# Sixteen-head attention: two fp16 terms on array halves, three PSUM banks each for scores and maxima, one straight plan

## The diff under test

- q and k are two fp16 terms; three products are stacked, 48 rows (50 with the maximum's two). Two heads share the 128 partitions, one from row 0 and one from row 64, so a matmul uses one half of the array's rows. A second factor of 64 (LIFT) scales the small terms.
- Scores and maxima alternate in the plan and use opposite halves. A matmul of the maxima is 512 keys wide, with its own reduction; the two results of a row are joined by a minimum. Scores and maxima have three banks of 512 columns each.
- One stacking step transposes 4 blocks instead of 8 and copies 128x512 instead of 128x1024.
- The split is done by GpSimd (six operations), not by the Vector engine (six operations) with GpSimd copies (four).
- Prologue, loop and epilogue are one straight list of steps, sorted by places, with no barrier between units.
- The order of steps in the plan of the two layers is another; their operations are the same.

```diff
-TERMS = 6
+TERMS = 3
 STACK = TERMS * HD1
+LANE = 64
+LIFT = 64.0
+ORDER = (0, 2, 1, 3)
...
+AT = {
+    "split_hi": 0.32, "split_lo": 0.66, "out_transpose": 0.88, "x_transpose": 0.96,
+    "max_hi": 4.27, "qk_project": 4.65, "out_project": 5.96, "max_lo": 6.05,
+    "stack": 6.8, "values": 7.75, "v_project": 10.07, "divide": 10.51,
+    "divide_apply": 11.73, "norm_stats": 11.96, "rope_cos": 13.84, "norm_mean": 14.68,
+    "max_rows": 18.73, "rope_sin": 19.48, "rope": 19.95, "norm_apply": 20.21,
+}
+
+
+def plan_attention():
+
+    units = B * G
+    timed = []
+
+    def put(place, kind, misc=False, **at):
+        timed.append((place, len(timed), kind, misc, at))
+
+    def project(place, b, t):
+        put(place + AT["x_transpose"], "x_transpose", True, t=t, batch=b)
+        put(place + AT["qk_project"], "qk_project", True, t=t, par=b % 2)
+        put(place + AT["v_project"], "v_project", True, t=t, par=b % 2)
+        for kind in ("rope_cos", "rope_sin", "rope"):
+            put(place + AT[kind], kind, t=t, par=b % 2)
+
+    def restack(place, u, t):
+        for kind in ("split_hi", "split_lo"):
+            put(place + AT[kind], kind, t=t, par=u // G % 2, g=u % G)
+        put(place + AT["stack"], "stack", True, t=t, slot=u % G)
+
+    def maximum(place, u, k):
+        half, pair, t, lane = k // 32, k // 16 % 2, k // 4 % TH, 1 - k // 2 % 2
+        put(place, "row_max", slot=u % G, j=2 * pair + lane, t=half * TH + t, part=k % 2)
+
+    def move_maxima(place, u, half):
+        for kind in ("max_hi", "max_lo", "max_rows"):
+            put(place + AT[kind], kind, kind == "max_rows", slot=u % G, half=half)
+
+    def finish(place, b, t):
+        put(place + AT["out_transpose"], "out_transpose", True, t=t, par=b % 2, batch=b)
+        for kind in ("out_project", "norm_stats", "norm_mean", "norm_apply"):
+            put(place + AT[kind], kind, kind == "out_project", t=t, par=b % 2, batch=b)
+
+    start = -64.0 - 16 * T
+    put(start - 40, "load_x", batch=0)
+    for t in range(T):
+        project(start + 16 * t - 24, 0, t)
+        restack(start + 16 * t, 0, t)
+        restack(-64.0 + 8 * t, 1, t)
+    put(-65.0, "load_x", batch=1)
+    for u in range(-1, units + 1):
+        b, g, base = u // G, u % G, 64.0 * u
+        if u + 1 < units:
+            for k in range(64):
+                maximum(base + k + 0.5, u + 1, k)
+            move_maxima(base + 32, u + 1, 0)
+            move_maxima(base + 64, u + 1, 1)
+        if u < 0:
+            continue
+        if u < units:
+            for k in range(64):
+                put(base + k, "scores", u=u, c=k // 4, j=ORDER[k % 4], slot=g)
+            for c in range(CYC):
+                put(base + 4 * c + AT["values"], "values", u=u, c=c, par=b % 2, g=g)
+        if u:
+            v = u - 1
+            for half in range(2):
+                for kind in ("divide", "divide_apply"):
+                    put(base + 16 * half + AT[kind], kind, kind == "divide", half=half, u=v, par=v // G % 2, g=v % G)
+        if u < units and g == 2 and b + 2 < B:
+            put(base, "load_x", batch=b + 2)
+        if u < units and g == 1:
+            put(base, "load_residual", par=b % 2, batch=b)
+        for k in range(4):
+            if g < 2 and b + 1 < B:
+                project(base + 16 * k, b + 1, 4 * g + k)
+            if g >= 2 and 1 <= b < B:
+                finish(base + 16 * k, b - 1, 4 * (g - 2) + k)
+        if u + 2 < units:
+            for t in range(T):
+                restack(base + 8 * t, u + 2, t)
+    for t in range(T):
+        finish(64.0 * (units + 1) + 16 * t, B - 1, t)
...
+    for place, _, kind, misc, at in sorted(timed):
         at["n"] = count.get(kind, 0)
         count[kind] = at["n"] + 1
-        if misc:
...
-        max_banks = [psum[:, 0:2, :], psum[:, 2:4, :]]
-        score_banks = [psum[:, 4, :], psum[:, 5, :]]
+        max_banks = [psum[:, k, :] for k in range(3)]
+        score_banks = [psum[:, 3 + k, :] for k in range(3)]
...
-        source = sb("a_source", [P, 2, 2, GRP, P], BF16)
-        stacks = sb("a_stacks", [P, G, 2, GRP, S], BF16)
-        row_max = sb("a_row_max", [P, GRP, T])
-        max_terms = sb("a_max_terms", [P, GRP, MAXR, TH], BF16)
-        max_row = sb("a_max_row", [GRP * MAXR * TH, P], BF16)
-        ident_b = sb("a_ident_b", [P, P], BF16)
+        source = sb("a_source", [P, 2, 2, GRP, LANE], F16)
+        stacks = sb("a_stacks", [P, G, 2, GRP // 2, S], F16)
+        row_max = sb("a_row_max", [P, 2, GRP, T])
+        row_joined = sb("a_row_joined", [P, GRP, TH])
+        max_terms = sb("a_max_terms", [P, GRP, MAXR, TH], F16)
+        max_row = sb("a_max_row", [GRP * MAXR * TH, P], F16)
+        ident_h = sb("a_ident_h", [P, P], F16)
...
+        def rows_of(head, rows):
+
+            return slice(head % 2 * LANE, head % 2 * LANE + rows), head // 2
+
...
+                            pe.wait_ge(dropped_done, 2 * (s.n + 1))
                             pe.wait_ge(lo_done, 2 * (s.n + 1))
-                            pe.wait_ge(dup_done, 4 * (s.n + 1))
-                            for w in range(2 * GRP):
-                                ins = pe.transpose(misc_half[:, w * P:(w + 1) * P],
-                                                   source[:, s.n % 2, w // GRP, w % GRP, :], ident_b[:])
+                            for w in range(GRP):
+                                pair = source[:, s.n % 2, w // 2, w % 2 * 2:w % 2 * 2 + 2, :].rearrange("p j r -> p (j r)")
+                                ins = pe.transpose(misc_half[:, w * P:(w + 1) * P], pair, ident_h[:])
                             ins.then_inc(misc_filled, 1)
                         if s.kind == "row_max":
                             if s.stack_need:
                                 pe.wait_ge(misc_taken, s.stack_need)
-                            if s.n >= 2:
-                                pe.wait_ge(max_taken, s.n - 1)
-                            q = stacks[0:STACK, s.slot, 0, s.j, s.t * P:(s.t + 1) * P]
-                            for h in range(2):
-                                k_rows = stacks[0:STACK, s.slot, 1, s.j, h * HALF:(h + 1) * HALF]
-                                ins = pe.matmul(max_banks[s.n % 2][:, h, :], q, k_rows, start=True, stop=True)
-                            ins.then_inc(max_scores, 1)
+                            if s.n >= 3:
+                                pe.wait_ge(max_taken, s.n - 2)
+                            rows, pair = rows_of(s.j, STACK)
+                            pe.matmul(max_banks[s.n % 3], stacks[rows, s.slot, 0, pair, s.t * P:(s.t + 1) * P],
+                                      stacks[rows, s.slot, 1, pair, s.part * HALF:(s.part + 1) * HALF],
+                                      start=True, stop=True).then_inc(max_scores, 1)
                         if s.kind == "max_rows":
                             pe.wait_ge(max_lo, s.n + 1)
                             pe.transpose(misc_half[0:GRP * MAXR * TH, 0:P], max_terms.rearrange("p a b c -> p (a b c)"),
-                                         ident_b[:]).then_inc(misc_filled, 1)
+                                         ident_h[:]).then_inc(misc_filled, 1)
                         if s.kind == "scores":
                             if s.rows_need:
                                 pe.wait_ge(max_row_stored, s.rows_need)
-                            if s.n >= 2:
-                                pe.wait_ge(probs_ready, s.n - 1)
+                            if s.n >= 3:
+                                pe.wait_ge(probs_ready, s.n - 2)
                             half, t = s.c // T, s.c % T
-                            k_rows = stacks[0:STACK + MAXR, s.slot, 1, s.j, t * P:(t + 1) * P]
-                            q = stacks[0:STACK + MAXR, s.slot, 0, s.j, half * HALF:(half + 1) * HALF]
-                            pe.matmul(score_banks[s.n % 2], k_rows, q, start=True, stop=True).then_inc(scores_ready, 1)
+                            rows, pair = rows_of(s.j, STACK + MAXR)
+                            k_rows = stacks[rows, s.slot, 1, pair, t * P:(t + 1) * P]
+                            q = stacks[rows, s.slot, 0, pair, half * HALF:(half + 1) * HALF]
+                            pe.matmul(score_banks[s.n % 3], k_rows, q, start=True, stop=True).then_inc(scores_ready, 1)
...
-                                                probs[:, GRP * (s.n % 2) + j, :], start=(t == 0), stop=(t == T - 1))
+                                                probs[:, GRP * (s.n % 2) + ORDER.index(j), :], start=(t == 0), stop=(t == T - 1))
...
-                        if s.kind in ("split_1", "rest_1", "split_2", "split_3"):
-                            rq = roped[:, s.par, s.t, :].rearrange("p (w h d) -> p w h d", w=2, h=H1)
-                            rq = rq[:, :, s.g * GRP:(s.g + 1) * GRP, :]
-                            src = terms(s.n % 2)
-                        if s.kind == "split_1":
-                            if (s.par, s.t) in roped_at:
```

(233 more changed lines are left out.)

34 lines of the change are left out of this document (11 added, 23 removed).

## The program it belongs to

```python
q = _apply_rope((x @ Wq.T + bq).reshape(B, S, H, hd).transpose(0, 2, 1, 3), cos, sin)
k = _apply_rope((x @ Wk.T + bk).reshape(B, S, H, hd).transpose(0, 2, 1, 3), cos, sin)
v = (x @ Wv.T + bv).reshape(B, S, H, hd).transpose(0, 2, 1, 3)
scores = jax.nn.softmax(jnp.einsum('bhqd,bhkd->bhqk', q, k) * inv_scale, axis=-1)
out = jnp.einsum('bhqk,bhkd->bhqd', scores, v).transpose(0, 2, 1, 3).reshape(B, S, D) @ Wo.T
x = _layernorm(x + out, axis=-1)
for l in range(DEPTH):               # DEPTH = 2, the "ffn" part
    y = _layer(y, ...)               # y starts as x: local attention, then MLP with gelu
x = _layernorm(x + y, axis=-1)
```

## The kernel as it stood

| what | value |
|---|---|
| time, median of 3 runs | 4960.77 us (4956.39 to 4962.46) |
| the profiled execution | 4965.39 us, span 4963.6 us, mean granted TensorE clock 0.973 |
| attention, about the first 2150 us | |
| of it 110 to 2090 us (1980 us) | PE busy 1898.51, DVE 1586.37, ACT 1432.53, POOL 586.69 us |
| first layer, 2150 to 3480 us (1330 us) | PE busy 1248.06, DVE 928.02, ACT 872.89, POOL 638.65 us |
| second layer, 3480 to 4963 us (1483 us) | PE busy 1375.69, DVE 1103.00, ACT 955.79, POOL 723.42 us |

### One profiled run, no edit

The page is one execution under the profiler, slowest core; times in us unless marked ns, Lnnn a source line. Parts: engine busy times, 40 slices in busy tenths (PEclk is TensorE's granted clock), DMA queues, the critical chain, the costliest instruction groups (busy, mean ns, idle before and its releaser), DMA issues. The chain is left out here.

```text
span 4963.6 us, 92256 instructions
## 1 busy us (share of the span) xinstructions
PE 4643.6 (94%) x30217; PEld 2886.3 (58%) x30217; DVE 3710.5 (75%) x8735; ACT 3324.3 (67%) x7034; POOL 2011.9 (41%) x2814
## 2 busy tenths in 40 slices
PE   6999999999999999967999999999769999999998
PEld 2333333333333333325788878888547888788886
DVE  4787878787878788855777777777457887888886
ACT  1677767776777677745767676766447676767674
POOL 4323232323232233214555554545145555555552
PEclk7999999999999999978999999999889999999999
DMA  1000000000000000010000000000110000000000
GB/s 31 10 16 12 16 13 16 12 15 14 15 13 15 13 14 13 15 58 16 17 18 16 18 17 20 15 19 13 41 35 20 23 27 22 26 23 24 23 25 24
DMA packets 115927, 98.54 MB, mean 20 GB/s; under 512 B 20512, under 2 KB 113268, under 8 KB 115444
## 3 DMA queue, kind: packets, MB, share of 16 engines
q1 hardware_dynamic: 105940, 89.24, 6.0%
q10 hardware_dynamic: 9504, 3.16, 0.3%
HBM read 57.22 MB, written 26.21 MB: 17 GB/s over the span
## 5 line engine op out<-in xcount | busy, mean ns | idle before, releaser
L478 DVE TENSOR_REDUCE a_row_max<-a_psum 128x1 f32<-128x1024 f32 x1056 | 1274.3, 1216 | 368.2 <-PE a_psum L362 367.8
L424 ACT ACTIVATE a_probs<-a_psum 128x512 f32<-128x512 f32 x2048 | 1178.7, 600 | 497.8 <-PE a_psum L376 459.7
L376 PE MATMUL a_psum<-a_stacks 98*128 98x512 bf16 x2048 | 775.2, 384 | 62.9 <-issue 17.8
L376 PEld LDWEIGHTS a_psum<-a_stacks 98*128 98x128 bf16 x2048 | 196.9, 96 | 815.8 <-issue 625.3
L362 PE MATMUL a_psum<-a_stacks 96*128 96x512 bf16 x2112 | 647.5, 388 | 9.3 <-DVE a_row_max L478 7.4
L553 POOL COPY a_source<-a_source 128x128 bf16<-128x128 bf16 x544 | 176.4, 351 | 1161.8 <-DVE a_source L463 1161.8
L383 PE MATMUL a_psum<-a_probs,a_v_ones 128*17 128x512 f32 x4096 | 538.2, 598 | 0.0
L1074 ACT ACTIVATE l_probs<-l_probs,l_neg_max 128x256 f32<-128x256 f32 (+1 forms) x1024 | 496.4, 490 | 0.3 <-DVE l_neg_max L1144 0.3
L1067 ACT COPY l_probs_t<-l_psum 128x512 f32<-128x512 f32 (+1 forms) x512 | 284.6, 556 | 287.7 <-PE l_psum L979 282.8
L1144 DVE CUSTOM_DVE_ANT_0 l_probs<-l_psum,l_mask 128x256 f32<-128x256 f32 (+1 forms) x1024 | 355.0, 403 | 162.1 <-PE l_psum L970 160.8
L1254 POOL TENSOR_TENSOR l_work_a<-l_work_a,l_work_b 128x512 f32<-128x512 f32 x256 | 392.7, 1534 | 186.8 <-DVE l_work_a L1134 170.3
(11 more groups left out here) (150 smaller groups left out, 10093.7 us busy)
## 6 DMA issues: line engine op xcount, KB each, us to landing
l_x<-x_scratch SPq DMA_DIRECT2D x128, 128.0 KB, 4.9
a_x_in<-x SPq DMA_DIRECT2D x10, 1024.0 KB, 5.4
x_scratch<-a_x_out SPq DMA_DIRECT2D x72, 128.0 KB, 1.7
a_x_res<-x SPq DMA_DIRECT2D x8, 1024.0 KB, 5.5
x_scratch<-l_x_out SPq DMA_DIRECT2D x64, 128.0 KB, 4.2
l_x_in<-x_scratch SPq DMA_DIRECT2D x64, 128.0 KB, 4.7
out<-l_x_out SPq DMA_DIRECT2D x64, 128.0 KB, 1.7
l_normed<-l_y SPq DMA_DIRECT2D x128, 63.5 KB
```

Source lines behind the costliest of these rows:

```text
L376: pe.matmul(score_banks[s.n % 2], k_rows, q, start=True, stop=True).then_inc(scores_ready, 1)
L424: act.activation(probs[:, s.n % (2 * GRP)], score_banks[s.n % 2], ACT.Exp, scale=float(INV_SCALE)).then_inc(probs_ready, 1)
L478: dve.tensor_reduce(row_max[:, s.j, s.t:s.t + 1], max_banks[s.n % 2], AX.XY, ALU.max, negate=True)\
```

## Forecast, written ahead of the run

TensorE was taken to bound the attention, with the Vector engine level after the change at 0.73 us per score, coupled to 0.80 us. 4961 - 400 (attention) - 10 (layers) gives 4550 us, range 4430 to 4710 us.

## Timing with the edit

Faster: a run takes 5.7% less time than it did.

The changed kernel takes 4677.83 us (median of 4 runs, 4672.69 to 4681.62) against 4960.19 us before: ratio 0.943, 95% interval 0.941 to 0.945, so 282 us faster. That is inside the forecast range and above the forecast of 4550 us.

The account below looks back on a forecast made before the run.

Parts of the forecast that it names:

- overlap of the halves: Attention, TensorE: the two array halves work at once, 0.22 us less per score; TensorE then needs about 0.73 us.
- TensorE without overlap: Attention, strongest opposing case: TensorE keeps 0.95 us, 1.0 us per score with waits; about 5000 us; slower given 0.04.
- Half the transposes for stacking: Attention, TensorE: stacking with half the transposes saves half of 77/1006, 0.04 us per score.
- a reduction of 512: Attention, Vector engine: 0.68 us each, 0.08 us more per score; losing the split's 0.15 us leaves 0.72 us.
- Coupled through three banks: Attention: TensorE and Vector engine need 0.73 us each; coupled through three banks, 0.80 us per score, 0.19 us less.
- Start and end of the attention: Outside the steady attention pace: stay about as long, so 2048 scores at 0.19 us less save about 400 us.
- The new order of the layers: The two layers after the attention: reordered steps save 10 us, with 30 us either way.

## Looking back

### Why the prediction was right, and where it was not

The main cause of the outcome: the attention takes 0.812 us per score instead of 0.994 us and ends 420 us earlier, by the overlap of array halves and the third banks together (without both the kernel takes 5101 us, 423 us more than the changed one), and the new order of the layers gives 133 us of it back, most of it through activation-table loads.

1. *TensorE bounds the attention, and overlap of the halves takes 0.22 us from its 0.99 us per score.* Right in mechanism, too large in size. Three scores in four start within 0.015 us of a maximum; with both put on the same half the starts lie 0.22 us apart and the kernel takes 128 us more (4806 against 4678 us). But the pace goes from 0.812 to 0.894 us per score, 0.08 us and not 0.22 us. The prediction put TensorE without overlap at 0.95 us per score; it took the whole pace of the kernel before for TensorE's work, of which 4% was idle. The Trainium skill, "TensorE: Matmul & The Clock Gate", section on packing small matmuls by row and column tiling, says that matmuls on different row groups of the array run concurrently (it measured tiles of 32 rows); this trace agrees, for 48 to 50 rows on each half.

2. *Half the transposes for stacking saves 0.04 us of TensorE per score.* The size was a little off: their rows fell from 77.03/1006 = 0.077 us to 61.13/1231 = 0.050 us, 0.027 us.

3. *The Vector engine gets from 0.79 us to 0.72 us, with 0.68 us for a reduction of 512.* Right: 681 ns, and 897/1231 = 0.73 us. (From half of 1217 ns to 0.68 us are 0.07 us; the sum took 0.08.) That it needed the split taken away was shown by giving it back: 0.86 us of Vector work per score, and 4885 us in all.

4. *Coupled through three banks, 0.80 us per score.* Measured 0.812. The prediction took the third banks for given and gave them no price. With two banks each the kernel takes 4936 us, 258 us more, more than the 128 us that the overlap is worth. Two banks for the scores only make 226 us of it: a score that waits until the exponential has read its bank holds up the maximum behind it, and the Vector engine's wait for maxima grows from 53 to 112 us of 1000 us with two banks each. Without third banks and without overlap the kernel takes 5101 us, 423 us more, and the attention ends at 2212 us, about where it did before (2204 us). From there the overlap alone gains 165 us (to 4936 us) and the third banks alone 295 us (to 4806 us), so each works without the other, and together they gain a little less than the sum.

   That the smaller transposes, the moved split and the straight plan give nothing by themselves is not shown by this. The kernel without the two has half the room for maxima that the kernel before had (two banks of 512 columns, not four). It takes 1.03 us per score against 0.994 us before and makes up for it outside this pace: 2212 - 2048 x 1.026 leaves 111 us, against 168 us before. The split, put back on the Vector engine, costs 207 us with all else changed. With the 128 and 258 us that is more than the 420 us gained, so these costs may not be added up.

5. *Start and end of the attention stay as they are, so 0.19 us less, 2048 times, makes about 400 us.* 2048 x (0.994 - 0.812) makes 373 us; the other 47 of the 420 us are start, end and the barriers between passes, which the sum had at zero. No run parts those.

6. *The new order of the layers saves 10 us, 30 us either way.* This is the step that failed: it costs 133 us, over four times the margin given. With the old order in the changed kernel the time is 4544 us, 6 us from the 4550 us forecast. That closeness is part luck: the pace gave 373 us and not 400, and start, end and barriers, put at nothing, gave about what was missing. The evidence was in the whole diff of the layers' plan and in the trace: an `exp` that stood before the first `gelu` now stands between the two, and the trace of the kernel before has loads of 1283 ns, 96 each, only on the two small operations around a pair of `gelu`. Three tiles in four have such a pair of `gelu`, so two more loads there make up to 192 x 1.28 = 246 us of Scalar engine time; the trace has 176 loads, 226 us. The Scalar engine was idle 30% of a steady layer before, and only a part reaches TensorE: its wait for the copy behind the second `gelu` grew from 1.9 to 102.6 us. Moving that one `exp` back ahead of the first `gelu` takes the 176 loads and this wait away and gives 4570 us: 108 of the 133 us. Where the other 25 us come from stays open. The Trainium skill, "ScalarE: Activation LUTs", section on table sets, puts `exp` and `gelu` in different sets and advises to batch activations by set. By that rule the trace agrees: the loads appear exactly where the two alternate.

The range of 4430 to 4710 us held, since it was wide enough for an error of 133 us; the likeliest case was 128 us too low.

### What to carry to other kernels

When a reordering is part of a change, read it engine by engine: on the Scalar engine count the switches between functions of different tables, at 1.28 us each here, and see whether the engine is one that TensorE waits for. When TensorE's work is cut by running two streams side by side, look at how many banks stand between it and its readers; here two banks for the scores and not three cost 226 us of 4678 us. Price parts of a joint change by taking each away alone and both together: removed alone, the overlap cost 128 us and the third banks 258 us; added alone to the kernel without both, they gained 165 and 295 us.

### What the hardware showed that was not expected

Matmuls with 48 to 50 rows of contraction on the lower and the upper half of the array start within 0.015 us of each other in three of four cases, each with results of 128 x 512 in a bank of its own. Each of the layers' 368 activation-table loads took 1283 ns. Scaling 128x64 elements took 370 to 372 ns on GpSimd, and 216 to 280 ns on the Vector engine; the six operations of a split added up to 332.6/154 = 2.16 us on GpSimd and 176.95/135 = 1.31 us on the Vector engine, and were still worth moving: GpSimd was idle 70% of the time before, and with them on the Vector engine the kernel takes 207 us more.
